# One recurrent kernel on eight cores: start-up loads regrouped, bias operands read as a broadcast column, and the first steps put in another order

### What is the reference?

```python
def _tower(x, w_in, b_in, blocks):
    h = _leaky(x @ w_in + b_in)                       # leaky: 0.2 * x below zero
    for w1, b1, w2, b2 in blocks:                     # two blocks, 128 x 128 weights
        h = _leaky(_leaky(h @ w1 + b1) @ w2 + b2 + h)
    return h

def step(prev_delta, xk):
    fk, k = xk
    d = jnp.where(k == 0, fk[:, DELTA_IDX], prev_delta)
    fk = fk.at[:, DELTA_IDX].set(d)
    fe = _tower(fk[:, :N_FLAT], fw_in, fb_in, flat_blocks)
    pe = _tower(fk[:, N_FLAT:], pw_in, pb_in, path_blocks)
    h = _leaky(jnp.concatenate([fe, pe], axis=-1) @ cw1 + cb1)
    delta = jax.nn.sigmoid(h @ cw2 + cb2)[:, 0]
    return (delta, delta)
```

### What does the change do?

Six things are altered. The first load of hidden weights, which held `fr1_w1` and `pr1_w1`, becomes two loads, one for each. The load of the input weights (`in_w`) goes from the head of the SyncE queue to the ScalarE queue, behind the load of the columns. The copies of the bias columns are gone, and each bias opening reads the 128x1 column as a broadcast to 64 columns. The calls of step 0 are in another order on TensorE, ScalarE and VectorE, and two path layers for steps 2 and 3 (`1a`, `1b`) go from step 1 into step 0. The places of the other early path layers and the set of those that ScalarE rectifies are altered; for a `1b` layer on ScalarE, TensorE adds the residual by a product with the identity. At the end, the last sigmoids of streams A and B are left out, as only `keep` is stored.

```diff
-LOADS = [["fr1_w1", "pr1_w1"], ["fr1_w2", "pr1_w2"], ["fr2_w1", "pr2_w1"], ["fr2_w2", "pr2_w2"],
+LOADS = [["fr1_w1"], ["pr1_w1"], ["fr1_w2", "pr1_w2"], ["fr2_w1", "pr2_w1"], ["fr2_w2", "pr2_w2"],
          ["cw1_flat", "cw1_path"]]
...
-SPREAD = {"bias_1a": "fr1_b1", "bias_1b": "fr1_b2", "bias_2a": "fr2_b1", "bias_2b": "fr2_b2", "bias_head": "cb1",
-          "bias_out": "cb2_signed"}
-ON_VECTOR = ("bias_1a", "bias_1b")
...
 FIRST_STEP = (("in", 1, 3),
+              ("x_w_T", 0, 1),
               ("1a", 1, 1),
               ("x", 1, 1),
               ("1b", 1, 1),
-              ("x_w_T", 0, 1),
+              ("1a", 2, 2),
               ("signs", 0, 1),
               ("2a", 1, 1),
-              ("x_1a", 0, 1))
-
-EARLY = ((1, AFTER_MOST_A, ("1a", 2, 2)),
+              ("x_1a", 0, 1),
+              ("1b", 2, 2))
+
+EARLY = ((1, AFTER_MOST_A, ("in", 4, 2)),
          (1, AFTER_MOST_A, ("x", 2, 2)),
          (1, AFTER_MOST_B, ("2b", 1, 1)),
-         (1, AFTER_1B_B, ("1b", 2, 2)),
-         (1, AFTER_2B_A, ("in", 4, 2)),
-         (2, AFTER_MOST_A, ("2a", 2, 2)),
-         (2, AFTER_MOST_A, ("1a", 4, 2)),
-         (2, AFTER_MOST_B, ("2b", 2, 2)),
-         (2, AFTER_1B_B, ("1b", 4, 2)),
+         (1, AFTER_1B_B, ("1a", 4, 2)),
+         (1, AFTER_2B_A, ("2a", 2, 2)),
+         (2, AFTER_MOST_A, ("2b", 2, 2)),
+         (2, AFTER_MOST_B, ("1b", 4, 2)),
          (2, AFTER_OUT_A, ("2a", 4, 2)),
          (3, AFTER_MOST_B, ("2b", 4, 2)))
 
-ON_SCALAR = (("2a", 2, 2), ("2a", 4, 2), ("1a", 2, 2), )
+ON_SCALAR = (("1b", 2, 2), ("2a", 4, 2), )
...
-            sp.dma_start(in_w[0:IN_ROWS, 0:2 * HID], dram["inputs"]).then_inc(s_inputs, 16)
...
-            def spread_column(name):
-                pool.tensor_scalar(bias[name], ones[:, 0:ROWS], column[SPREAD[name]], None, ALU.mult)\
-                    .then_inc(s_spread, 1)
-
-            pool.wait_ge(s_columns, 16)
-            for name in ("bias_2a", "bias_2b", "bias_head"):
-                spread_column(name)
...
             act.dma_start(columns_sb[:, :], dram["columns"]).then_inc(s_columns, 16)
+            act.dma_start(in_w[0:IN_ROWS, 0:2 * HID], dram["inputs"]).then_inc(s_inputs, 16)
             act.wait_ge(s_row_zeros, 1)
...
+            first_flat_layer(0)
             first_path_layer(0)
             path_layer(("in", 1, 3))
-            first_flat_layer(0)
             first_path_layer(1)
...
             next_sigma("B", 0)
+            path_layer(("1b", 2, 2))
...
-                next_sigma("A", k)
+                if k + 1 < STEPS:
+                    next_sigma("A", k)
                 layer_a("B", k, s_head, l_head, z_head, s_l_head)
                 planned(k, AFTER_OUT_A)
-            next_sigma("B", STEPS - 1)
+            for which in STREAMS:
+                act.wait_ge(s_out[which], STEPS - 1)
             keep(STEPS - 1)
...
             dve.wait_ge(s_delta_w, DELTA_COLUMNS)
+            path_layer(("x_w_T", 0, 1))
             path_layer(("1a", 1, 1))
             path_layer(("x", 1, 1))
             path_layer(("1b", 1, 1))
-            path_layer(("x_w_T", 0, 1))
+            path_layer(("1a", 2, 2))
             path_layer(("signs", 0, 1))
             path_layer(("2a", 1, 1))
...
             def open_bias(dst, name):
-                return product(dst, "identity", bias[name])
+                return product(dst, "identity", column[name].to_broadcast([HID, ROWS]))
...
             product(first_path[0][0], "in", x_of(0)).then_inc(s_path0_mm, 1)
-            path_layer(("in", 1, 3))
             product(first_flat[0][0], "x", x_of(0))
             pe.wait_ge(s_delta_row, 16)
             onto(first_flat[0][0], "delta_row", x_of(0)).then_inc(s_flat_mm, 1)
+            path_layer(("in", 1, 3))
             pe.wait_ge(s_identity, 1)
-            pe.wait_ge(s_spread_a, 1)
-            open_bias(z_1a, "bias_1a")
+            pe.wait_ge(s_columns, 16)
+            open_bias(z_1a, "fr1_b1")
             first_path_layer(1, "pr1_w1", True)
+            path_layer(("x_w_T", 0, 1))
+            first_flat_layer(1, "fr1_w1")
+            path_layer(("1a", 1, 1))
             pe.wait_ge(s_identity, 1)
-            pe.wait_ge(s_spread_a, 2)
-            open_bias(z_1b, "bias_1b")
-            first_flat_layer(1, "fr1_w1")
+            pe.wait_ge(s_columns, 16)
+            open_bias(z_1b, "fr1_b2")
 
             pe.wait_ge(s_flat, 1)
             pe.wait_ge(s_path0, 1)
             product(first_path[2][0], "identity", ring(p_in, 0))
-            path_layer(("1a", 1, 1))
             pe.wait_ge(s_flat, 1)
             onto(z_1b, "identity", f_in[:, :])
+            path_layer(("x", 1, 1))
             first_flat_layer(2, "fr1_w2")
             first_path_layer(2, "pr1_w2", False)
-            path_layer(("x", 1, 1))
-            pe.wait_ge(s_spread, 1)
-            open_bias(z_2a, "bias_2a")
+            path_layer(("1b", 1, 1))
+            open_bias(z_2a, "fr2_b1")
             first_flat_layer(3, "fr2_w1")
-            path_layer(("1b", 1, 1))
+
+            pe.wait_ge(s_path0, 1)
+            open_bias(z_2b, "fr2_b2")
 
             pe.wait_ge(s_flat, 2)
             first_path_layer(3, "pr2_w1", True)
-
-            pe.wait_ge(s_path0, 1)
-            pe.wait_ge(s_spread, 2)
-            open_bias(z_2b, "bias_2b")
-            pe.wait_ge(s_flat, 3)
-            onto(z_2b, "identity", res1[:, :])
-
-            pe.wait_ge(s_path0, 3)
-            pe.wait_ge(s_spread, 3)
-            open_bias(z_head, "bias_head")
-            path_layer(("x_w_T", 0, 1))
-            first_flat_layer(4, "fr2_w2")
+            path_layer(("1a", 2, 2))
 
             pe.wait_ge(s_flat, 3)
             pe.wait_ge(s_path0, 3)
             product(first_path[4][0], "identity", ring(p_res1, 0))
+            pe.wait_ge(s_flat, 3)
+            onto(z_2b, "identity", res1[:, :])
+            first_flat_layer(4, "fr2_w2")
             first_path_layer(4, "pr2_w2", False)
             path_layer(("signs", 0, 1))
 
-            pe.wait_ge(s_flat, 4)
-            open_bias(z_2a, "bias_2a")
-            path_layer(("2a", 1, 1))
+            pe.wait_ge(s_path0, 3)
+            open_bias(z_head, "cb1")
+
+            pe.wait_ge(s_path0, 2)
+            pe.wait_ge(s_delta_w, DELTA_COLUMNS)
+            open_bias(z_out, "cb2_signed")
             pe.wait_ge(loaded["cw1_flat"], 16)
             pe.wait_ge(s_flat, 5)
             onto(z_head, "cw1_flat", res2[:, :])
-
-            pe.wait_ge(s_path0, 2)
-            pe.wait_ge(s_spread, 4)
-            open_bias(z_out, "bias_out")
+            path_layer(("2a", 1, 1))
             pe.wait_ge(loaded["cw1_path"], 16)
             pe.wait_ge(s_path0, 5)
             onto(z_head, "cw1_path", ring(p_res2, 0)).then_inc(s_flat_mm, 1)
             wait_read(pe, ("signs", 0, 1))
             pe.wait_ge(s_flat, 6)
             onto(z_out, "cw2_signed", l_head[:, :]).then_inc(s_out0, 1)
+            path_layer(("1b", 2, 2))
 
             pe.wait_ge(s_path0, 4)
             wait_read(pe, ("x_1a", 0, 1))
             product(z_1a, "x_1a", x_of(1))
+
+            pe.wait_ge(s_flat, 4)
+            open_bias(z_2a, "fr2_b1")
             pe.wait_ge(s_sized, 2)
 
             for k in range(1, STEPS):
...
-                open_bias(z_2b, "bias_2b")
+                open_bias(z_2b, "fr2_b2")
...
```

More of the change, by code:

```diff
@@ L120, in build @@
         ones, identity = sb("ones", [HID, HID]), sb("identity", [HID, HID])
-        spread = sb("spread", [HID, len(SPREAD) * ROWS])
-        bias = {n: spread[:, i * ROWS:(i + 1) * ROWS] for i, n in enumerate(SPREAD)}
         weight["identity"], weight["ones"] = identity[:, :], ones[:, :]
@@ L172, in build @@
         loaded = {n: s for names, s in zip(LOADS, s_loaded) for n in names}
-        s_delta_w, s_zeros_T, s_signed, s_sized, s_diagonal, s_spread, s_spread_a, s_x_w_T = (
-            sem(n) for n in ("s_delta_w", "s_zeros_T", "s_signed", "s_sized", "s_diagonal", "s_spread", "s_spread_a",
-                             "s_x_w_T"))
+        s_delta_w, s_zeros_T, s_signed, s_sized, s_diagonal, s_x_w_T = (
+            sem(n) for n in ("s_delta_w", "s_zeros_T", "s_signed", "s_sized", "s_diagonal", "s_x_w_T"))
         s_flat_mm, s_path0_mm, s_flat, s_path0, s_out0 = (
@@ L278, in _ @@
             pool.tensor_scalar(sign_diagonal[:, :], identity[:, :], sign[:, :], None, ALU.mult).then_inc(s_diagonal, 1)
-            pool.wait_ge(s_delta_w, DELTA_COLUMNS)
-            spread_column("bias_out")
             pool.memset(in_w[:, 3 * HID:], 0.0).then_inc(s_inputs_zeros, 1)
@@ L456, in _ @@
             dve.wait_ge(s_columns, 16)
-            for name in ON_VECTOR:
-                dve.tensor_copy(bias[name], column[SPREAD[name]].to_broadcast([HID, ROWS])).then_inc(s_spread_a, 1)
             make(below[:, :], column["delta_w"], 0.0, ALU.is_lt)
```

### Where does the old version spend its time?

The page is one execution under the profiler, slowest core; times in us unless marked ns, Lnnn a source line. Parts: engine busy times, 40 slices in busy tenths (PEclk is TensorE's granted clock), DMA queues, the critical chain, the costliest instruction groups (busy, mean ns, idle before and its releaser), DMA issues.

```text
span 505.9 us, 31431 instructions; the slowest of 8 cores (504.4 to 505.9 us)
## 1 busy us (share of the span) xinstructions
PE 501.3 (99%) x13836; PEld 476.8 (94%) x13836; DVE 340.2 (67%) x1417; ACT 333.1 (66%) x1732; POOL 12.0 (2%) x19
## 2 busy tenths in 40 slices
PE   8999999999999999999999999999999999999997
PEld 6999999999999999999999999999999999999997
DVE  5766667767667666677676676666666766766662
ACT  3666666666666666666666666666666666666665
POOL 8100000000000000000000000000000000000000
PEclk9999999999999999999999999999999999999999
DMA  2000000000000000000000000000000000000000
GB/s 61 12 4 3 5 4 10 5 3 4 5 5 4 10 5 4 5 5 3 4 5 11 4 3 5 4 4 5 9 4 6 4 4 4 4 4 5 5 3 3
DMA packets 1311, 3.19 MB, mean 6 GB/s; under 512 B 356, under 2 KB 1093, under 8 KB 1173
## 3 DMA queue, kind: packets, MB, share of 16 engines
q1 hardware_dynamic: 1030, 1.19, 0.9%
q10 hardware_dynamic: 146, 0.01, 0.0%
HBM read 1.16 MB, written 0.03 MB: 2 GB/s over the span
## 4 chain that ended last, share of the span: by engine, by line
PE 98%; DMA 1%; ACT 0%; issue 0%; SPq 0%; DVE 0%; ACTq 0%
PE ps_path L493 19%; PE ps_1a L493 17%; PE ps_2b L493 15%; PE ps_head L493 13%; PE ps_2a L493 13%; PE ps_1b L493 12%; PE ps_out L493 10%; DMA hidden_w<-hidden 1%; ACT res L293 0%; SPq L226 0%; SPq L225 0%; PE ps_path L521 0%; DVE in_w L400 0%; PE ps_path L522 0%; ACT l_head L293 0%
## 5 line engine op out<-in xcount | busy, mean ns | idle before, releaser
L437 DVE TENSOR_TENSOR most_in<-sigma,minus_ring 128x32 f32<-128x32 f32 x254 | 48.9, 193 | 108.4 <-ACT sigma L325 108.4
L293 ACT ACTIVATE l_1a<-ps_1a 128x32 f32<-128x32 f32 (+1 forms) x255 | 50.3, 197 | 46.2 <-PE ps_1a L493 40.2
L493 PE MATMUL ps_1b<-l_1a,hidden_w 128*64 128x32 f32 (+1 forms) x1020 | 77.4, 231 | 0.0
L493 PE MATMUL ps_2a<-res,hidden_w 128*64 128x32 f32 (+1 forms) x1020 | 76.8, 230 | 0.2
L493 PE MATMUL ps_2b<-res,identity 128*64 128x32 f32 (+1 forms) x1020 | 73.5, 223 | 0.0
L493 PE MATMUL ps_out<-l_head,sized_w 128*64 128x32 f32 (+1 forms) x1020 | 72.8, 222 | 0.3 <-ACT l_head L293 0.3
L493 PE MATMUL ps_1a<-sigma,sized_w 128*64 128x32 f32 x1016 | 72.4, 221 | 0.0
L293 ACT ACTIVATE res<-ps_1b 128x32 f32<-128x32 f32 (+1 forms) x255 | 50.3, 197 | 33.5 <-PE ps_1b L493 23.4
L493 PE MATMUL ps_1a<-most_in,sized_w 128*64 128x32 f32 x1016 | 72.2, 221 | 0.0
L493 PE MATMUL ps_head<-res,hidden_w 128*64 128x32 f32 (+1 forms) x1020 | 70.7, 218 | 0.2
L442 DVE SCALAR_TENSOR_TENSOR f_in<-most_in,pos_size,rest_in 128x32 f32<-128x32 f32 x254 | 64.0, 252 | 9.0
(11 more groups left out here) (115 smaller groups left out, 1197.8 us busy)
## 6 DMA issues: line engine op xcount, KB each, us to landing
hidden_w<-hidden SPq DMA_DIRECT2D x5, 128.0 KB, 3.6
x_all<-x SPq DMA_DIRECT2D x4, 78.0 KB
x_all<-x SPq DMA_DIRECT2D x2, 32.0 KB, 2.6
x_all<-x SPq DMA_DIRECT2D x1, 52.0 KB
out<-delta SPq DMA_DIRECT2D x3, 8.0 KB
in_w<-inputs SPq DMA_DIRECT2D x1, 32.0 KB, 1.6
x_all<-x SPq DMA_DIRECT2D x1, 26.0 KB
columns_sb<-columns ACTq DMA_DIRECT2D x1, 6.0 KB, 1.8
```

Of the source, the lines that this page charges most:

```text
L293: return act.activation(dst, src, ACT.Prelu, bias=0.0, scale=1.0, alpha=NEG)
L437: dve.tensor_tensor(half(most_in, which), of, half(ring(minus_ring, k), which), ALU.max)\
L493: last = pe.matmul(dst[at:at + TILE, :], w[:, at:at + TILE], src, start=start, stop=True, skip_group_check=True)
```

### How fast was the old version?

| | |
|---|---|
| median of 3 executions | 507.14 us (506.75 to 507.81) |
| the profiled execution | 507.62 us, span 505.9 us on its slowest core |
| spans of the eight cores | 504.4 to 505.9 us, granted TensorE clock 0.999 to 1.0 |
| busy share of the span | TensorE 99%, VectorE 67%, ScalarE 66%, GpSimd 2% |
| chain that ended last | TensorE 98%, DMA 1% |

### What happened to the run time?

The edit hardly moved the run time (+0.31%).

| | before | after |
|---|---|---|
| median of 9 executions | 507.14 us (506.47 to 508.1) | 508.72 us (508.33 to 509.34) |
| ratio after to before | | 1.0031, 95% interval 1.0021 to 1.0042 |
| span of the profiled execution | 505.9 us | 506.7 us |
| spans of the eight cores | 504.4 to 505.9 us | 504.8 to 506.7 us |
| first product of step 0 starts, median of the cores | 3.07 us | 4.77 us |

The account below looks back on a forecast made before the run. The prediction took TensorE to bound nearly the whole span, with steady steps unchanged. Its terms, -0.4 - 0.1 - 0.1 + 0.2 - 0.2 = -0.6 us, gave 506.5 us, range 505.2 to 507.8 us.

Parts of the forecast that it names:

- half of the data starts about one issue earlier: At the start: with input weights on the other queue, half the data starts sooner; `pr1_w1` lands 0.4 us earlier.
- The gain that was to come from the loads, 0.4 us: At the start: `pr1_w1` lands 0.4 us earlier, within TensorE's idle gap of 0.49 us; term -0.4 us.
- The broadcast operand, no cost: In the steady steps: bias openings reading a broadcast column cost the same as before; steps counted as unchanged.
- The way to a slower time that the prediction named, 6 ns on each opening: 508 steady bias openings: broadcast float32 operand adds 3.0 us, giving 509.5 us; chance of slower by over 0.2%: 0.16.
- The orders, +0.2 us for one more product and -0.2 us for a short wait filled: Steps 0 and 1: `1b` for steps 2 and 3 needs one more product, +0.2 us, filling a wait, -0.2 us.
- The end, 0.10 us: At the end: the delta activation no longer starts behind the sigmoid; term -0.1 us.
- The price of a product falling from 0.21 to 0.12 us: Early steps, until about 10 us: the drop in product cost may come a little earlier; term -0.1 us.
- over 1 us if it came sooner: Early steps: cheaper products a few microseconds sooner as the gap closes; chance of faster by over 0.2%: 0.40.

Follow-up runs that it names:

- the first four experiments: Input load put back in the changed kernel (507.81 us) or alone moved (509.24 us); hidden loads held back (511.0 us); split alone (507.69 us). Kernel before: 507.65 us.
- the last two: Changed kernel with input weights ahead of the columns on the ScalarE queue (508.35 us), and with both load changes undone (507.20 us). Kernel before: 507.25 us.

### Why was the prediction wrong?

**Outcome.** 506.5 us was predicted, in a range of 505.2 to 507.8 us; 508.72 us was measured against 507.14 us before, ratio 1.0031 (1.0021 to 1.0042). The main cause is the move of the input weights' load from the head of the SyncE queue to second place on the ScalarE queue. It landed 3.2 to 3.5 us after its issue on seven of eight cores, instead of 1.6 to 1.8 us, so that the first product of step 0 started at 4.77 us instead of 3.07 us (medians of the cores). With that one line put back the changed kernel took 507.81 us, ratio 1.0001 (0.9990 to 1.0013) to the kernel before; with that one line alone moved, the kernel before took 509.24 us, ratio 1.0028 (1.0016 to 1.0039).

**The step that failed.** The prediction read the move only for what it gives: "half of the data starts about one issue earlier". It took over the landing of the input weights without a term for it, although they gate the first product and so everything behind. In the kernel before, TensorE began step 0 at 3.06 us, right behind the warm-up products, and the input weights had landed at about 2.5 us: the slack was about 0.5 us. In the changed kernel they landed at about 4.7 us, 2.2 us later, of which 0.44 us is the later issue. What went beyond the slack was paid, less the short wait that TensorE had had in front of its first product with hidden weights, `pr1_w1`. Paid were 1.70 us at the first product and 1.50 us at `pr1_w1` (4.81 to 6.31 us), and 1.32 us at the last delta activation.

**The gain that was to come from the loads, 0.4 us.** Splitting the load of the first hidden weights and starting half of it earlier was to bring `pr1_w1` 0.4 us sooner. On most cores there was less than that to gain. The product that needs `pr1_w1` started at 5.31 us on the slowest core, but at 4.76 to 4.81 us on five of the eight. Core 3 of the kernel before:

```profile
4.38 0.45 PE L493 MATMUL ps_1a<-spread,identity 128*64 128x64 f32 x4
4.80 0.48 PE L493 MATMUL ps_out<-p_in,hidden_w 128*64 128x64 f32 x4
```

The starts are 0.42 us apart where products that wait for nothing are 0.21 us apart, so about 0.2 us could be won there, though the column of idle time shows none: it counts the pipelined end of the product in front as work. By the same working it was 0.1 to 0.3 us on six cores, 0.5 us on core 1 and 0.7 us on the slowest. And the landing didn't get earlier: with the split alone the product went from 4.81 to 5.19 us (medians), as `pr1_w1` had become the second of two loads. In the changed kernel, on core 6, where the input weights were early, it started at 5.13 us, where it had been 4.76 us. The kernel with the split alone took 507.69 us, ratio 1.0004 (0.9993 to 1.0015).

**The broadcast operand, no cost.** This held. Between 100 and 450 us, the 364 records of one of the four openings of a step kept TensorE busy for 28.6 us both before and after, and the mean record took 236 ns in all four. The way to a slower time that the prediction named, 6 ns on each opening, was therefore not what happened.

**The orders, +0.2 us for one more product and -0.2 us for a short wait filled.** With both changes of the loads undone, what is left of the change took 507.20 us, ratio 0.9996 (0.9987 to 1.0005). That leaves room for a gain of 0.7 us or a loss of 0.3 us, so the terms can't be told apart, and their sum of nothing is not contradicted.

**The end, 0.10 us.** Mis-sized: from the last product to the delta activation it was 0.45 us and is 0.41 us. The sigmoid and the delta activation had overlapped, with starts 0.10 us apart, and most of the wait was for the product.

**The price of a product falling from 0.21 to 0.12 us.** The prediction gave it 0.1 us, or over 1 us if it came sooner. It came later: on the eight cores at 5.43 to 10.11 us before and at 7.25 to 10.83 us after, medians 7.33 and 9.63 us. How much of that delay is due to the longer idle time in front of step 0, and what it cost, is not shown; on one and the same kernel it differs by over 4 us from core to core (last section).

**What stays open.** Why the load is late in its new place is shown only in part. With the hidden loads held back until it had landed, the first product still started at 4.24 us (median, one execution), so that they account for about 0.5 of the 1.7 us. The rest is seen in the DMA queues' packets, but not explained. In the changed kernel, slowest core, those of 2.6 to 3.0 us, of 3.0 to 3.4 us and of 3.8 to 4.2 us (queue, packets, MB, share of 16 engines; q1 is the SyncE queue, q10 the ScalarE queue):

```profile
q1 hardware_dynamic: 68, 0.03, 27.4%
q10 hardware_dynamic: 21, 0.01, 9.6%
...
q1 hardware_dynamic: 7, 0.00, 31.4%
...
q1 hardware_dynamic: 89, 0.04, 53.2%
q10 hardware_dynamic: 14, 0.01, 7.1%
```

Of the ScalarE queue's 194 packets, 173 had begun by 3.0 us, then none for 0.8 us, then the last 21, and with them the landing. In those 0.8 us only 11 packets began on the other queue either, and the 7 that began at 3.0 to 3.4 us took 31.4% of the engines' time, 2.0 us in all: some packets took far longer than others. The Trainium skill (DMA: Bandwidth & Descriptors, "Queues, rings and completion order") says that both queues feed rings on the same 16 DMA engines, and that a load's semaphore increment lands only after every earlier write of its engine, from whichever queue. By that rule a few slow packets, of either queue, are enough to hold back a landing, and the traces agree. With the hidden loads held back and the other queue empty, three packets of the load itself took over 1.5 us on core 3, and 4 last packets without data (0.00 MB) followed at 3.8 to 4.2 us, just ahead of the landing. In the changed kernel part of the load's own data came only behind the pause, the 0.01 MB above. Why single packets are that slow, and why it struck this load in its new place and hardly ever in the old one, stays open.

### What carries over to other kernels?

A load that gates the first work belongs first on its queue: in these kernels that place gave the input weights 1.6 to 2.0 us on all cores but one, which had 2.7 us. When a load changes place, ask of each load that moves, not only of those that move up, when it lands and who waits for it: here a load of 32 KB issued 0.44 us later, second on the other queue, landed 2.2 us later and was used 1.7 us later. And read a wait at the start on all cores, by the starts of the products: on the slowest core about 0.7 us was lost in front of the first hidden weights, on six of the eight 0.1 to 0.3 us.

### What did the runs show of the hardware?

The end of TensorE's slow phase differs from core to core, and with it the span, by more than this whole change. A product of 64 columns on full weights (four records) costs 0.21 us at first, 53 ns a record, which is 64 columns at 1.2 GHz; later it costs 0.12 us, close to 64 columns at 2.4 GHz. The column of the granted clock shows 1.00 in both stretches, so only the steps of the chain tell the level here. In the changed kernel with the input load put back, cores 0 and 3 had the same work at nearly the same times, with the first product at 3.15 and 3.13 us and that with `pr1_w1` at 5.19 and 5.33 us. Chain of core 0:

```profile
5.19 0.34 PE ps_out L478 x4
5.52 0.09 PE ps_path L478 x4
...
6.54 0.12 PE ps_head L478 x4
```

Chain of core 3:

```profile
7.51 0.21 PE ps_head L478 x4
...
9.48 0.39 PE ps_2b L478 x8
9.87 0.12 PE ps_1b L478 x4
```

One rose at about 5.5 us, the other at 9.87 us. Their last delta activations start at 502.33 and 504.09 us, 1.76 us apart. The 4.35 us between the two rises would account for it: work of that length shrinks by about 1.9 us when a product costs 0.12 instead of 0.21 us, an estimate from these steps. The slowest of eight cores sets the time, so a core that rises late hides what the others gain. Nor are the cores alike in this: on the chip of the first four experiments core 3 alone had the longest span in 21 of 25 executions of the kernel before, on that of the last two core 7 in 12 of 19. The Trainium skill (TensorE: Matmul & The Clock Gate, "What's actually happening") says that the point at which the clock rises varies from run to run of one kernel; here it varies, from 5.5 to 9.9 us, over the cores of one execution.
